# Offset convolutions of three deformable convolutions: weights stationary and pixels streamed, in place of pixels stationary and weights streamed

## The diff under test

The offset convolution takes its weights (up to 128 input rows x 2 x taps) as the stationary operand and streams the pixels of the image, 512 at a time, so that the offsets come out with 2 x taps on the partitions and 1,024 pixels along the row. A visit's work is cut by products (7, 16 or 29, each in two halves) and no longer by pixel tiles. In the slot ahead of `prepare`, ScalarE copies the offsets from PSUM into memory that the arrays of cells occupy, and TensorE transposes them in eight pieces back into the layout in PSUM that `prepare` reads. The slots for the products are one fewer. Two semaphores are new.

```diff
--- before.py
+++ after.py
@@ -838,17 +838,19 @@
         self.units = [(j, *piece) for j in range(TILES) for piece in self.pieces]
         count = len(self.units)
 
-        self.tiles_from = 1 if count == TILES else 2
+        self.products_from = 1 if count == TILES else 2
         self.prepare_at = count - (2 if count == TILES else 5)
-        self.conv_slots = self.prepare_at - self.tiles_from
-
-    def tiles_at(self, u):
-
-
-        at = u - self.tiles_from
+        self.conv_slots = self.prepare_at - 1 - self.products_from
+        self.turn_at = self.products_from + self.conv_slots
+        self.products = self.side * self.x_pairs + 1
+
+    def products_at(self, u, of):
+
+
+        at = u - self.products_from
         if not 0 <= at < self.conv_slots:
             return range(0)
-        return range(at * TILES // self.conv_slots, (at + 1) * TILES // self.conv_slots)
+        return range(at * of.products // self.conv_slots, (at + 1) * of.products // self.conv_slots)
 
     def copies(self, x_pair):
 
@@ -887,6 +889,8 @@
         self.image_ready = shared("image_ready", 2 * conv.side)
         self.table_ready = k.counter(f"{name}_table_ready", 16 * 4 * ROWS)
         self.offsets_ready = shared("offsets_ready")
+        self.offsets_copied = shared("offsets_copied")
+        self.offsets_turned = shared("offsets_turned")
         self.positions_taken = shared("positions_taken")
         self.indices_ready = shared("indices_ready")
         self.doubled = shared("doubled")
@@ -1024,8 +1028,9 @@
         def_stage = k.sbuf(ctx, "def_stage", [P, 2, TILES, 2, C])
         hold = k.sbuf(ctx, "def_hold", [P, 2, TILES, C])
         position = k.sbuf(ctx, "def_position", [P, TILES, 2 * most])
-        cell = k.sbuf(ctx, "def_cell", [P, TILES, 2 * most])
-        over_cell = k.sbuf(ctx, "def_over_cell", [P, TILES, 2 * most])
+        cells_of = k.sbuf(ctx, "def_cells", [P, 2, TILES * 2 * most])
+        cell, over_cell = (cells_of[:, i].rearrange("p (t n) -> p t n", t=TILES) for i in range(2))
+        by_offset = cells_of[:].rearrange("p i n -> p (i n)")[0:2 * most, 0:N]
         index = k.sbuf(ctx, "def_index", [P, 2, TILES, most], U32)
         share = k.sbuf(ctx, "def_share", [P, 2, TILES, most, 4])
         widest = max((end - first) * s.patch for s in convs for _, first, end in s.pieces)
@@ -1447,20 +1452,33 @@
                 turn_stage(v.which, v.turned)
                 pe.wait_ge(*v.image_ready.now(pair))
 
-            def convolve(p, pair, tiles):
+            def convolve(p, pair, products):
                 v = visits[p]
                 s = v.conv
-                for j in tiles:
-                    to = offsets_ps[:, j, 0:2 * s.taps]
-                    for n in range(s.side * s.x_pairs):
+                for n in products:
+                    for half in range(2):
+                        to = wide_ps[0:2 * s.taps, halves[half]]
+                        if n == s.products - 1:
+                            last = nc.tensor.matmul(to, s.off_b[:], pixel[:, halves[half]], start=False, stop=True)
+                            continue
                         y, x = divmod(n, s.x_pairs)
                         rows = s.copies(x)
-                        first = j * ROWS + y * s.gap + MARGIN - s.pad
-                        nc.tensor.matmul(to, image[rows, x, first:first + ROWS, :].rearrange("c h w -> c (h w)"),
-                                         s.off_w[rows, n, :], start=(n == 0), stop=False)
-                    last = nc.tensor.matmul(to, pixel[:, j * P:j * P + P], s.off_b[:], start=False, stop=True)
-                    if j == TILES - 1:
+                        first = half * H // 2 + y * s.gap + MARGIN - s.pad
+                        last = nc.tensor.matmul(to, s.off_w[rows, n, :],
+                                                image[rows, x, first:first + H // 2, :].rearrange("c h w -> c (h w)"),
+                                                start=(n == 0), stop=False)
+                    if n == s.products - 1:
                         last.then_inc(v.offsets_ready.sem, 1)
+
+            def turn_offsets(p, pair):
+                v = visits[p]
+                both = 2 * v.conv.taps
+                pe.wait_ge(*v.offsets_copied.now(pair))
+                k.settle(pe)
+                for j in range(TILES):
+                    last = nc.tensor.transpose(offsets_ps[:, j, 0:both], by_offset[0:both, j * P:j * P + P],
+                                               c["ident"][0:both, 0:both])
+                last.then_inc(v.offsets_turned.sem, 1)
 
             def finish(which, pair):
                 pe.wait_ge(*visits[4 + which].doubled.now(pair))
@@ -1482,13 +1500,15 @@
             for v in visits[::2]:
                 v.turned.counter.open_with(pe)
                 v.offsets_ready.counter.open_with(pe)
+                v.offsets_turned.counter.open_with(pe)
             last_turned[0].counter.open_with(pe)
             gated[0].counter.open_with(pe)
             for slot in range(slots):
                 which, q = divmod(slot, IMAGE_SLOTS)
                 before(q, which)
             turn_image(0, 0)
-            convolve(0, 0, range(TILES))
+            convolve(0, 0, range(visits[0].conv.products))
+            turn_offsets(0, 0)
             with pe.Fori(0, IMAGE_PAIRS) as pair:
                 for slot in range(slots):
                     which, q = divmod(slot, IMAGE_SLOTS)
@@ -1498,7 +1518,10 @@
                         if p == len(visits) - 1:
                             finish(0, pair)
                         turn_image(*next_visit(p, pair))
-                    convolve(*next_visit(p, pair), v.conv.tiles_at(u))
+                    following = next_visit(p, pair)
+                    convolve(*following, v.conv.products_at(u, visits[following[0]].conv))
+                    if u == v.conv.turn_at:
+                        turn_offsets(*following)
                 finish(1, pair)
 
         @block.scalar
@@ -1596,6 +1619,12 @@
                     else:
                         act.sem_inc(v.image_ready.sem, 1)
 
+            def copy_offsets(p, pair):
+                v = visits[p]
+                both = 2 * v.conv.taps
+                act.wait_ge(*v.offsets_ready.now(pair))
+                nc.scalar.activation(by_offset[0:both], wide_ps[0:both], ACT.Copy).then_inc(v.offsets_copied.sem, 1)
+
             def finish(which, pair):
                 v = visits[4 + which]
                 act.wait_ge(*combined.now(pair, v.end()))
@@ -1615,11 +1644,13 @@
             for v in visits[::2]:
                 v.image_ready.counter.open_with(act)
                 v.doubled.counter.open_with(act)
+                v.offsets_copied.counter.open_with(act)
             last_ready[0].counter.open_with(act)
             for slot in range(slots):
                 which, q = divmod(slot, IMAGE_SLOTS)
                 before(q, which)
             place_image(0, 0)
+            copy_offsets(0, 0)
             with act.Fori(0, IMAGE_PAIRS) as pair:
                 for slot in range(slots):
                     which, q = divmod(slot, IMAGE_SLOTS)
@@ -1629,6 +1660,9 @@
                         if p == len(visits) - 1:
                             finish(0, pair)
                         place_image(*next_visit(p, pair))
+                    if u == v.conv.turn_at:
+                        act.wait_ge(*combined.now(pair, v.base + 1))
+                        copy_offsets(*next_visit(p, pair))
                 finish(1, pair)
 
         @block.vector
@@ -1754,7 +1788,7 @@
                 s = v.conv
                 taps = s.taps
                 both = slice(0, 2 * taps)
-                dve.wait_ge(*v.offsets_ready.now(pair))
+                dve.wait_ge(*v.offsets_turned.now(pair))
                 pos, cells, above = (t[:, :, both] for t in (position, cell, over_cell))
                 ints = above.bitcast(I32)
```

## The computation

```python
def deform_depthwise(x, offsets, w, ks, pad, dil):
    K = ks * ks
    off = offsets.reshape(B, K, 2, H, W)
    dy, dx = (off[:, :, 0], off[:, :, 1])
    ...
    sampled = v00 * (1 - wy) * (1 - wx) + v01 * (1 - wy) * wx + v10 * wy * (1 - wx) + v11 * wy * wx
    return jnp.einsum('bckhw,ck->bchw', sampled, w.reshape(C, K))

xs = jnp.split(x, 4, axis=1)
off1 = conv2d(xs[1], w_off2, b_off2, pad=1, dil=1)           # 16 channels, 3x3 -> 18
y1 = deform_depthwise(xs[1], off1, w_def2, ks=3, pad=1, dil=1)
c3_in = jnp.concatenate((y1, xs[2]), axis=1)
off2 = conv2d(c3_in, w_off3, b_off3, pad=2, dil=1)           # 32 channels, 5x5 -> 50
y2 = deform_depthwise(c3_in, off2, w_def3, ks=5, pad=2, dil=1)
c4_in = jnp.concatenate((y2, xs[3]), axis=1)
off3 = conv2d(c4_in, w_off4, b_off4, pad=9, dil=3)           # 48 channels, 7x7 -> 98
y3 = deform_depthwise(c4_in, off3, w_def4, ks=7, pad=9, dil=3)
out = conv2d(jnp.concatenate((xs[0], y3), axis=1), w5, b5, pad=0, dil=1)
return u * out
```

## Baseline

| | |
|---|---|
| time, median of three runs | 18,046.84 us (17,999.69 to 18,055.55) |
| the profiled execution | 18,033.35 us, span 18,031.6 us |
| busy in the span: TensorE, VectorE, GpSimd, ScalarE | 13,412.8, 11,850.0, 10,371.2, 4,730.1 us |
| mean granted clock of TensorE | 0.767 |
| L1459, offset products on TensorE | 12,640 records, 2,284.2 us busy, mean 316 ns |
| L1153, gathers on GpSimd | 10,624 in six groups, means 947 to 954 ns |
| one pair of images in the loop | 1,741 us |

### Profiler output for the unedited kernel

How to read it: one execution, slowest core, us unless ns; L and a number is a source line. 1 busy time by engine, 2 the same in 40 slices (tenths; PEclk the granted TensorE clock), 3 DMA queues, 4 the chain that set the end, 5 groups by cost and what they waited for, 6 DMA issues and landing times. The chain is left out here.

```text
span 18031.6 us, 185741 instructions
## 1 busy us (share of the span) xinstructions
PE 13412.8 (74%) x59620; PEld 8361.3 (46%) x59620; DVE 11850.0 (66%) x14833; ACT 4730.1 (26%) x7425; POOL 10371.2 (58%) x10837
## 2 busy tenths in 40 slices
PE   5777677766777677767776876677767675799987
PEld 3455444544454454435443544354535442455542
DVE  2235775577557756774677467746765777799975
ACT  2332222222222222222222222222322222222235
POOL 0027776777677767776777677777777774100012
PEclk9877776777677767776777677667767776899988
DMA  1012232233223322332233223222322231000000
GB/s 38 18 27 64 80 96 59 68 84 93 58 69 88 90 56 70 90 89 54 72 91 87 51 74 93 78 58 77 94 71 61 76 98 56 6 1 1 1 6 16
DMA packets 792143, 1108.12 MB, mean 61 GB/s; under 512 B 479968, under 2 KB 587713, under 8 KB 790285
## 3 DMA queue, kind: packets, MB, share of 16 engines
q0 software_dynamic: 440320, 864.71, 17.9%
q1 hardware_dynamic: 350824, 231.19, 5.5%
HBM read 1048.17 MB, written 49.00 MB: 61 GB/s over the span
## 5 line engine op out<-in xcount | busy, mean ns | idle before, releaser
L1153 POOL DMA_INDIRECT def_patches<-def2a_table,def_index x3136 | 2989.7, 953 | 1104.3 <-issue 922.1
L1153 POOL DMA_INDIRECT def_patches<-def2b_table,def_index x3136 | 2972.2, 948 | 1002.9 <-issue 938.6
L1799 DVE TENSOR_TENSOR def_patches<-def_patches,def_sums_ps 128x1344 f32<-128x1344 f32 (+3 forms) x1408 | 1975.2, 1403 | 2365.7 <-DMA def_patches<-def1b_table,def_index 758.4
L1295 PE MATMUL pre_ps<-pre_work,attn_value 128*32 128x128 f32 x18432 | 3276.9, 337 | 0.0
L1801 DVE TENSOR_REDUCE def_sums_ps<-def_patches 128x336 f32<-128x1344 f32 (+3 forms) x1408 | 3095.4, 2198 | 48.6
L1295 PEld LDWEIGHTS pre_ps<-pre_work,attn_value 128*32 128x32 f32 x18432 | 2283.3, 135 | 784.3 <-issue 566.9
L1540 ACT ACTIVATE pre_work<-pre_ps 128x512 f32<-128x512 f32 x2304 | 1375.6, 597 | 4340.6 <-PE pre_ps L1285 4316.3
L1285 PE MATMUL pre_ps<-ident,pre_work 128*128 128x128 f32 x9216 | 2040.1, 360 | 556.1 <-ACT pre_work L1533 527.5
L1459 PE MATMUL def_wide_ps<-def_off_w,def_image 128*128 128x98 f32 (+4 forms) x12640 | 2284.2, 316 | 3.6 <-ACT def_image L1593 3.6
L1272 PE MATMUL pre_ps<-attn_turned 64*128 64x512 bf16 x2304 | 868.0, 464 | 1827.8 <-DVE attn_low L1706 1591.9
L1706 DVE CUSTOM_DVE_ANT_0 pre_logits<-pre_ps,attn_bias 128x1024 f32<-128x1024 f32 x1152 | 1410.8, 1225 | 1189.3 <-PE pre_ps L1272 757.6
(11 more groups left out here) (337 smaller groups left out, 13583.0 us busy)
## 6 DMA issues: line engine op xcount, KB each, us to landing
attn_bias<-bias_windows SPq DMA_DIRECT2D x576, 240.0 KB
def_patches<-def2a_table,def_index POOLq DMA_INDIRECT x3136
def_patches<-def2b_table,def_index POOLq DMA_INDIRECT x3136
def_patches<-def1a_table,def_index POOLq DMA_INDIRECT x1600
def_patches<-def1b_table,def_index POOLq DMA_INDIRECT x1600
def_patches<-def0a_table,def_index POOLq DMA_INDIRECT x576
def_patches<-def0b_table,def_index POOLq DMA_INDIRECT x576
def_stage<-mid_normed SPq DMA_DIRECT2D x34, 256.0 KB, 4.4
```

The costliest lines, as they stand in the source:

```text
L1153: nc.gpsimd.indirect_dma_start(patches[:, n % BUFFERS, (t - first) * s.patch:(t - first + 1) * s.patch], None, v.table[:], bass.IndirectOf ...
L1295: last = nc.tensor.matmul(back[lane:lane + LANE, t * P:t * P + P], value[:, at, h, :], probs_t[:, i % 2, at * P:at * P + P], start=(at == ...
L1799: step.then(v_.tensor_tensor(corners, corners, over(shares, one), ALU.mult))
```

## Timing with the edit

The edit saved 1.7% of the run time.

The changed kernel takes 17,737.68 us (median of four runs, 17,728.9 to 17,739.47), against 18,044.54 us for the kernel before (four runs, the three of the table and one more): a ratio of 0.9834, with a 95% interval of 0.9817 to 0.9851, so 1.7% or 307 us faster.

The account below looks back on a forecast made before the run. Issue of gathers on GpSimd was taken as the bound. Savings of 7 to 10 us before 5x5, some 3 a visit earlier and a microsecond or two elsewhere gave 12 a pair, about 96 in eight: 17,950 us, range 17,830 to 18,060.

Parts of the forecast that it names:

- the gathers on GpSimd bound the loop: Image-pair loop: issue of gathers on GpSimd bounds a pair of 1741 us, with some 80 us waiting for VectorE.
- the gain lies in its waits, some 80 us in a pair: GpSimd in the loop: its waits for VectorE, some 80 us a pair, cap the gain at 640 us in eight.
- the old products are paced by loading 128 columns: TensorE's offset products: 784 narrow ones per pair, paced by loading 128 columns of weights, become 196 of 512 streamed columns.
- the offsets before the first 5x5 would take 46 us: Short visit before 5x5: 64 records at 0.72 us, for a clock of 0.64, take 46 us instead of about 57.
- the copy and transposes 4 more that nothing overlaps: Short visit before 5x5: ScalarE's copy and TensorE's transposes add about 4 us that nothing overlaps.
- the index wait there would shrink by 7 to 10 us: Short visit before 5x5: GpSimd waited 20.9 us for indices; the change saves 7 to 10 us.
- the one a visit earlier by 3: Visit before that of the first 5x5 offsets: some 3 us saved from the other 13.3 us of index waits.
- the 7x7 offsets are hidden behind the gathers: Long visits: everything else TensorE does for the offsets is hidden behind the gathers.
- the other waits come from other work and lose a microsecond or two: Turn from one image to the next: other waits come from other work and stay, save a microsecond or two.
- TensorE would stall behind ScalarE's copy: Slower case, 18,120 us: TensorE stalls in each of six visits, each turn costing 2 to 3 us; slower had chance 0.12.
- long streams would lower the clock: Slower case, 18,120 us: low clock makes 32 products at 1.8 us as long as the old; slower had chance 0.12.

## Looking back

### Why the prediction had the cause and direction right and the size wrong

**The main cause.** The kernel became 307 us faster because TensorE needs less time in two short visits of 8 slots in each pair of images (a visit is the stretch in which GpSimd gathers for one image), in which the offsets of the second 3x3 image and of the first 5x5 image are made. GpSimd, whose gathers set the pace of the loop, had waited there for gather indices: 250 us in eight pairs. It waits 8 us now. With the new form for the 3x3 and 5x5 convolutions alone the kernel took 17,807.73 us, 1.22% less than before; with the new form for the 7x7 offsets alone it took 17,967.65 us, 0.33% less. With the old form and half of the 3x3 and 5x5 products left out it took 17,799.64 us, and those waits were 24 us, so the form as such is not needed, only shorter work. With products of zeros added to the new form in the same columns it took 17,876.32 us, 0.71% less than before, and the waits for indices were back, at 155 us. (The percentages are against runs of the kernel before taken beside each.)

**That the gathers on GpSimd bound the loop, and that the gain lies in its waits, some 80 us in a pair: right.** Its busy time is 10,371 us before and 10,374 after. Between the profiled executions, its waits for indices, for VectorE's combining of gathered rows (`def_parts`) and at the turn of a pair fell by 323 us, of which 22 are short ones that now count as "issue", and the span by 304.5. The waits at the turn of a pair, 149 us before and 150 after, stayed as forecast; those for the combining did not.

**That the old products are paced by loading 128 columns: right, as far as the rows show.** At the high clock 56 old records took 8.68 us, and the loads beside them 8.52, 152 ns each, in these rows of the kernel before:

```profile
5574.76 8.68 PE L1459 MATMUL def_wide_ps<-def_off_w,def_image 128*128 128x98 f32 x56
...
5574.76 8.52 PEld L1459 LDWEIGHTS def_wide_ps<-def_off_w,def_image 128*128 128x128 f32 x56 [1.19 <-issue]
```

Streaming alone would take about 88 ns for 98 columns, an estimate from the 0.46 us of a record with 512. The Trainium skill, "TensorE: Matmul & The Clock Gate", section "LDWEIGHTS (loading the stationary operand)", says that the cost of a load goes by its columns and not by the contraction. The trace agrees that fewer columns load faster: in the visit before the first 5x5 the mean load went from 190 ns (45.63 us over 240) at 128 columns to 109 ns (6.54 us over 60) at 50, though at a higher clock. No run here varies the contraction alone.

**That the offsets before the first 5x5 would take 46 us, at 0.72 us a record for a granted clock of 0.64, and the copy and transposes 4 more that nothing overlaps: this is the step that failed.** The clock was taken over from the kernel before. It rose to 0.83 in that visit, and the 60 product records took 27.5 us, every one at the high clock (16 of them in 7.33 us), with 1.9 for the bias and 0.7 for the transposes. TensorE did other work during the copy and waited 0.69 us for it. So the offsets took 30 us, against 57.5 before and 50 in the forecast; at 0.46 us a record, the high level, the forecast's own sum would have given 29 in place of 46. The rest of TensorE's work in the visit, which the change does not touch, also went faster, from 45 us to 38. Together 102.5 us became 67.7 where the forecast amounts to about 95. The faster rest was not needed for the gain: with half of the products left out in the old form, the offsets took 24.4 us and the rest 45.7, and GpSimd had no wait for the first 5x5 image either. How much the clock is worth is seen in the run with products of zeros. Its offsets took 64 us, more than before the change, yet the visit lasted 102 us and not 110, because the other work took 28 us at a clock of 0.93.

**That the index wait there would shrink by 7 to 10 us, and the one a visit earlier by 3: too small for the same reason.** In the stretch with the earlier one the 3x3 products took 14.1 us and the bias 1.9, against 21.5 and 4.2 before, and the clock rose from 0.61 to 0.72. The wait before the first 5x5 went from 18.8 us in the mean to nothing, since the indices now come while gathers are still being issued. The wait before the second 3x3 went from 12.5 to 0.7. The gain ended where the gathers' own pace, 72 x 1.25 = 90 us, became the limit (the first-image visit has the wait at the turn of a pair, 19 us, on top). A small part of the gain before the second 3x3 came from the order: with the old form and tiles that ended one slot earlier, that wait lost 2 us.

**That the 7x7 offsets are hidden behind the gathers, and that the other waits come from other work and lose a microsecond or two: wrong by 7 us in a pair.** On average the 7x7 offsets are hidden. But each tile (128 pixels) of them came in one lump of 56 records, and in the visit of the first 7x7 image such lumps stood in chains of dependent steps of the other pipelines. In three pairs one of them took 15.47 us at the low clock, VectorE idled behind it, and GpSimd's longest wait for the combining, which ended some 70 us later, was 23.2 to 23.5 us; in three others it took 8.68 us at the high clock, and that wait was 13.6; in the last two, 9.4 and 9.5 us, it was 14.8 and 18.6. With products in slices of 2 to 4 us the wait was 11 to 12 in every pair. A second lump, of 14 us, between the first score and the next one of the second image's attention, came after that wait and left one of 0.8 to 1.8 us behind it. Over the loop the waits of both kinds in this visit fell from 154 to 95 us (waits under 0.35 us left out). The old form with its tiles one slot earlier, which moved the lumps to other steps, got the same there, 98 us, and took 17,973.94 us in all (ratio 0.998, 0.997 to 0.9991). So this share came without less work, from where the lumps lay. How it divides between the two is read from the trace; no run moved one alone.

**The sum.** In a pair the two index waits gave 18.8 and 11.8 us and the combining waits of the first 7x7 image 7.3, 37.9 us together; the forecast had 12, or 96 in eight pairs against the 307 measured. Over the whole execution the waits for indices fell by 253.6 us (11.5 of them ahead of the loop, where the first 3x3 offsets are made with nothing beside them) and those for the combining by 70.5, of which 22 are short ones that now count as "issue". That makes 302 of the span's 304.5 us.

**That TensorE would stall behind ScalarE's copy, and that long streams would lower the clock, the strongest way to a slower kernel: it did not happen.** Over the whole execution TensorE waited 18.6 us for these copies, at most 1.2 us at a time, where that forecast had 2 to 3 us for each of 48. The clock rose in both short visits.

**What stays open** is why the clock is higher. The busy share doesn't tell it: before the change TensorE was busy for 93% of that visit at a clock of 0.66, and with products of zeros for 91% at 0.93. The same 56 records with 98 streamed columns, one behind the other, ran at 0.50 for 15.3 us in one pair and at 1.00 for 8.5 us in another. Nor did long streams alone bring a high clock: in the visit of the second 5x5 image, where the 7x7 offsets are made, it was 0.85 with the old products of 98 streamed columns and 0.83 with 512. The visits differ in their other work too, and no run separated what set the clock.

### What to carry to other kernels

An engine that is hidden on average still sets the pace in the stages that are too short for its work. Compare its busy time with the length of each stage, not of the loop, and take the floor of the stage (here 72 gathers) as the limit of the gain. Where a change takes work off TensorE, don't carry the old granted clock over: give the sum once at each level, for the other work in the stretch too. A background job in one piece costs most where it stands in a chain of dependent steps (here such jobs of 9 to 15 us cost about 7 us in a pair, more in pairs where they met the low clock); cut it, or move it to where the engine idles.

### What the runs showed of the hardware

Two products of 50 stationary columns each, with outputs that start at rows 0 and 64 of PSUM, ran in the time of one: 84 added products per pair left TensorE's busy time at 12,511 us, against 12,520 without them, and the kernel at a ratio of 0.9832 to the one before, against 0.9834. The Trainium skill, "TensorE: Matmul & The Clock Gate", section "Part 3: Packing small matmuls — row/col tiling", says that small products in distinct parts of the array run at the same time, with starts about 4 ns apart. The trace agrees that they run at the same time; their starts were 10 ns apart here. Products of zeros of the same size, sent to the same columns, took their full time (30.61 us for 60 records), and the ratio was 0.9929 instead of 0.9832. Whoever adds work to load an engine has to look whether the work ran alone.

In the visit before the first 5x5 the granted clock was 0.93 with long streams and added products of zeros, and 0.66 before the change, though TensorE was busy for nearly the same share of it (91% and 93%). In the visit of the second 5x5 image, where the products changed in the same way, it stayed: 0.85 before and 0.83 after.
